# Attention over edges on one core: message sums one turn later, and five slots for the turned products of the initial rows

## The chip, the core and the metric

The kernel runs on one core of a Trainium2 chip. The metric is the device time of one execution in microseconds (us), lower is better. Engines are named as in the profile: PE is TensorE, PEld its weight loads, DVE VectorE, ACT ScalarE, POOL GpSimd, SP SyncE, whose queue issues most transfers.

## The reference, cut to what matters

A graph network of four sublayers on 3125 nodes of 128 features and 50000 edges, sorted by their target `dst`. The change is in the second sublayer, three rounds of this attention with 3 heads of 128:

```python
edge_features = jnp.concatenate([h[dst_idx], h[src_idx] * dir_w, dir_w, lower_adj_feat], axis=-1)
edge_attr = edge_features @ W_ee + b_ee
h_cur = h
for i in range(NUM_LAYERS):            # 3
    residual = h_cur @ W_res + b_res if i == 0 else h_cur
    h_t = _transformer_conv(h_cur, src_idx, dst_idx, edge_attr, ...)
    h_cur = jax.nn.relu(h_t + residual)
return jnp.concatenate([h, h_cur], axis=-1) @ W_ctr + b_ctr

# _transformer_conv
q, k, v = x @ Wq + bq, x @ Wk + bk, x @ Wv + bv        # each (n, H, C)
e = e_attr @ We + be
alpha = (q[dst] * (k[src] + e)).sum(-1) / sqrt(C)
w = softmax of alpha over the edges of one dst
out = segment_sum((v[src] + e) * w, dst).mean over heads
return out + x @ Ws + bs
```

## The kernel before, in words

The nodes are cut into 75 windows (`NW`) of 42, and a window's edges fit in 768 places (`S`), 6 tiles (`T`) of 128. The weight matrices are folded, so that only gathered rows are needed: of an edge, the source's current features x, the product dx of the source's initial features and the edge's scalar `dir_w`, and 21 geometric values. The buffer `y` (five slots, `U` = `WC` = 5) holds them for five windows at a time, one slot a window. A turn of the pipeline handles one window w, on every engine in an order written out by hand, with semaphores between them. Five windows make a chunk, whose outputs are computed together. There are three layers `l` of 75 turns, with a short drain at the end of each.

What each engine does in turn w:

- **GpSimd** (`gather`) fetches the rows of a window in six indirect transfers, one a tile (L2282). For window g it waits for the sums of g-5, which free the slot of `y`, and for the indices `src` of g; ahead of the third transfer for the scores of g-3; ahead of the fifth for the turned features T1 of g-2.
- **VectorE** (`turn`) writes the indices of w+4 (L2733), forms dx of w+1 in place (`weigh`, L2704), its masks (`mask`, L2709 and L2713), the denominator of w-1, the maximum of w's scores (L2719), a chunk's outputs, and splits the turned sums of w-2 (`split_sums`, L2739 and L2741).
- **TensorE** (`turn`) computes the scores of w (`scores`: geometry L2331, mask L2337, and products with turned rows L2346), turns the weights of w-1 (`turn_weights`, L2354), turns the features of w+1 (`turn_features`, L2319: 12 tiles in three groups T0, T1, T2 in the first layer, where dx is turned too; 6 tiles in two groups later), does the chunk's products that fall into the turn (`outputs` L2393 to L2402, `keys` L2424, `geometry` L2437), multiplies weights with rows for the message sums of w-1 (`sums`, L2362), and turns the sums of w-2 (`turn_sums`, L2381).
- **ScalarE** (`turn`) copies the turned weights of w-1 (`copy_weights` into `pT`, L2580), the turned features of w+1 (`copy_features` into `yT`, L2566), takes the exponentials of w (L2573), and copies the sums of w-1 (`copy_sums` into `agr`, L2588).
- **SyncE** (`sp_turn`) loads geometry, keys and queries of w+4 behind the sums of w-1 (`sp_load`), and stores what a finished chunk gives to the next layer.

The turned dx is the same in all layers. So the first layer stores it (`sp_store_dx`), and the second and third load it (`sp_load_dx`) instead of turning it again. Both go through the second half of `yT`, which has three slots of [x | dx]; `p`, `pT` and `agr` have three slots as well, used as `SLOT` = (0, 1, 0, 1, 2). The load of window w+2 waits for the scores of w, which read the same slot. The sums of w-1 wait for a copy that ScalarE makes in the same turn:

```python
def sums(w, u):
    pe.wait_ge(pT_ok.sem, pT_ok.of(w, "P"))
```

Of the kernel before, what the change touches and what calls it, by code (L numbers as in the profile page):

```python
# [19 lines left out]
NW = -(-N // WN)  # L20
NP = NW * WN
WH = WN * H
T = 6
# [2058 lines left out]
def attention_windows(k, l, h0, x, outT, sb, sem, steps, hop, before):  # L2082
# [14 lines left out]
    SLOT_OF = (2, 3, 0, 1, 4)  # L2097
# [6 lines left out]
    yT = sb("yT", [D, 3, 2, S])  # L2104
# [14 lines left out]
    if l == 0:  # L2119
        cleared, deg_in, has_ok = sem("cleared"), sem("deg_in"), sem("has_ok")  # L2120
    if queries:
# [21 lines left out]
    in_, dx_moved = ([sem(f"{n}{u}", shared=True) for u in range(U)] for n in ("in", "dx"))  # L2143
    in_base, dx_base = 96 * (NW // U) * l, 16 * (NW // U) * l
# [8 lines left out]
    yT_ok = steps("yT_ok", [f"T{n}" for n in TURNS], U, NW)  # L2153
# [15 lines left out]
    def started(w, n):  # L2169
        return not isinstance(w, int) or w >= n  # L2170

# [10 lines left out]
    def sp_load(sp, w, u):  # L2182
# [3 lines left out]
        for v in range(V):  # L2186
# [6 lines left out]
                     qs_from[bass.ds(w, 1), :, :].rearrange("w k n -> (w k) n")).then_inc(in_[u], 16)  # L2193

    def sp_store_dx(sp, w, u):
        sp.wait_ge(yT_ok.sem, yT_ok.of(w, "T2"))
        sp.dma_start(d["dxT"][bass.ds(w, 1), :, :].rearrange("w f s -> (w f) s"), yT[:, SLOT[u], 1, :]).then_inc(dx_moved[u], 16)
# [37 lines left out]
    def loads(sp, us):  # L2235
        for u in us:
            sp_load(sp, u, u)
            if l and u < 2:
                sp_load_dx(sp, u, u)
# [8 lines left out]
    def last_rows(sp):  # L2248
        if l == 0:
            for u in range(U):  # L2250
                sp.wait_ge(dx_moved[u], 16 * (NW // U))
# [15 lines left out]
    def gpsimd(pool):  # L2267
        def gather(w, u):
# [26 lines left out]
    def tensor(pe):  # L2295
# [27 lines left out]
        def scores(w, u, i):  # L2323
            pe.wait_ge(in_[u], (i + 1) * 96 + in_base)
# [1876 lines left out]
```

## Time and profile before

| | |
|---|---|
| median of 3 runs | 4450.94 us (4449.16 to 4452.38) |
| the profiled execution's own time | 4455.03 us |
| its span | 4453.2 us |
| PE busy | 3466.8 us (78%) |
| PEld busy | 2072.9 us (47%) |
| DVE busy | 1820.2 us (41%) |
| POOL busy | 1814.0 us (41%) |
| ACT busy | 1431.7 us (32%) |
| DMA | 675.29 MB, mean 152 GB/s |
| the three attention layers | about 1305 to 3680 us of the span |

Times in the profile are counted from the span's start. "Idle before" is the time that an engine stood still just ahead of a group's instructions, and "<-" names what ended it. "issue" is a wait for nothing that the profile shows, "remote" a signal whose sender it does not tell.

### The profile page before, as it was taken

How to read it: one execution, taken by the hardware profiler on the slowest of the kernel's cores; microseconds unless marked ns; L12 is line 12 of the kernel's file. 1: busy time of each engine (PE TensorE's matmuls, PEld its weight loads, DVE VectorE, ACT ScalarE, POOL GpSimd, SP SyncE). 2: the span in 40 equal slices, each digit the busy share in tenths (PEclk: the TensorE clock that was granted, in tenths of full speed). 3: DMA queues.
4: the chain of work that ended last, by engine and by line, in shares of the span. 5: the costliest groups of instructions: out<-in, count | busy, mean ns of one | idle time of the engine just before them, and what ended most of it. 6: DMA issues, size and time to landing. Idle time of an engine off the chain costs nothing. (4 is left out here: it accounts for less than half of the span.)

```text
span 4453.2 us, 82389 instructions
## 1 busy us (share of the span) xinstructions
PE 3466.8 (78%) x22381; PEld 2072.9 (47%) x22381; DVE 1820.2 (41%) x5369; ACT 1431.7 (32%) x3483; POOL 1814.0 (41%) x1907
## 2 busy tenths in 40 slices
PE   4888888875757887777677777757777777999998
PEld 2555555553534454444344444434433444555564
DVE  4566665556643333333333333323333333244222
ACT  3444444442343333333123222312222223122122
POOL 2444444430044555654565566456666540000000
PEclk8999999997978999999789989978888888999999
DMA  5666665546554555554666666656666654553223
GB/s 135 173 174 175 178 178 157 145 124 175 154 159 121 138 134 133 136 135 119 166 175 171 174 176 174 161 156 159 164 162 165 160 132 155 179 179 129 70 86 132
DMA packets 716528, 675.29 MB, mean 152 GB/s; under 512 B 382359, under 2 KB 542945, under 8 KB 716117
## 3 DMA queue, kind: packets, MB, share of 16 engines
q1 hardware_dynamic: 622598, 466.26, 36.4%
q0 software_dynamic: 77008, 200.24, 17.5%
q10 hardware_dynamic: 16768, 6.91, 0.6%
q8 instruction: 76, 1.25, 0.1%
q14 instruction: 78, 0.64, 0.0%
HBM read 530.84 MB, written 142.28 MB: 151 GB/s over the span
## 5 line engine op out<-in xcount | busy, mean ns | idle before, releaser
L2282 POOL DMA_INDIRECT l_y<-s_lrows,l_src x1344 | 1355.8, 1009 | 990.7 <-issue 345.8
L2362 PE MATMUL ps<-l_y,aw_pT 128*63 128x277 f32 x2700 | 439.7, 469 | 256.1 <-ACT aw_pT L2580 250.6
L3393 PE MATMUL ps<-nl_adj,nl_table 126*128 126x504 bf16 (+1 forms) x3150 | 630.1, 356 | 2.3 <-DVE nl_table L3628 2.3
L2346 PE MATMUL ps<-aw_yT,aw_qt 128*63 128x384 f32 x1800 | 375.5, 526 | 151.1 <-DMA aw_yT<-s_dxT 76.1
L987 POOL DMA_INDIRECT em_gs<-s_rows,em_idx x400 | 390.7, 977 | 175.6 <-issue 99.6
L3393 PEld LDWEIGHTS ps<-nl_adj,nl_table 126*128 126x128 bf16 x3150 | 301.3, 96 | 297.7 <-issue 3.2
L2739 DVE COPY aw_axd<-ps 128x252 f32<-128x252 f32 x225 | 94.6, 420 | 842.5 <-remote 471.8
L2319 PE MATMUL ps<-ident,l_y 128*128 128x128 f32 x1800 | 284.5, 294 | 146.5 <-issue 85.7
L2362 PEld LDWEIGHTS ps<-l_y,aw_pT 128*63 128x63 f32 x2700 | 196.8, 154 | 431.3 <-ACT aw_pT L2580 281.5
L2566 ACT ACTIVATE aw_yT<-ps 128x512 f32<-128x512 f32 (+1 forms) x525 | 261.6, 536 | 254.6 <-remote 127.8
L2580 ACT ACTIVATE aw_pT<-ps 128x381 f32<-128x381 f32 x225 | 109.7, 487 | 723.5 <-remote 523.9
L2319 PEld LDWEIGHTS ps<-ident,l_y 128*128 128x128 f32 x1800 | 223.8, 152 | 195.8 <-issue 127.0
L2719 DVE TENSOR_REDUCE aw_mx<-ps 127x1 f32<-127x384 f32 x225 | 124.4, 553 | 387.8 <-remote 338.2
L2588 ACT ACTIVATE aw_agr<-ps,aw_inv 127x277 f32<-127x277 f32 x225 | 110.6, 492 | 483.7 <-remote 181.2
L1095 ACT ACTIVATE em_a<-ps,ei_bias 128x512 f32<-128x512 f32 x200 | 137.4, 687 | 385.0 <-PE ps L1049 212.6
L2346 PEld LDWEIGHTS ps<-aw_yT,aw_qt 128*63 128x63 f32 x1800 | 107.9, 147 | 269.6 <-DMA aw_yT<-s_dxT 99.2
L2704 DVE TENSOR_TENSOR l_y<-l_y 128x768 f32<-128x768 f32 x225 | 212.4, 944 | 33.2 <-issue 24.0
L1051 PE MATMUL ps<-em_a,ei_aw 128*128 128x512 f32 x200 | 118.6, 677 | 124.8 <-ACT em_a L1095 124.3
L1178 DVE COPY em_a<-ps 104x128 f32<-104x128 f32 x100 | 29.2, 292 | 345.8 <-remote 259.9
L1236 DVE TENSOR_SCALAR em_oh_key<-ei_iota_key,em_key 128x546 bf16<-128x546 int16 x450 | 169.2, 376 | 0.0
L983 POOL COPY em_idx<-idx_all 128x8 int32 x100 | 18.8, 188 | 353.9 <-DVE em_t L1182 298.0
L1095 ACT ACTIVATE em_h<-ps,ei_bias 128x512 f32<-128x512 f32 x200 | 136.4, 682 | 56.7 <-PE ps L1049 19.7
(381 smaller groups left out, 6005.4 us busy)
## 6 DMA issues: line engine op xcount, KB each, us to landing
nl_adj<-s_adj SPq DMA_DIRECT2D x20, 3100.8 KB
aw_yT<-s_dxT SPq DMA_DIRECT2D x150, 384.0 KB
aw_geoS<-s_geoS SPq DMA_DIRECT2D x450, 94.5 KB
nl_adj<-s_adj SPq DMA_DIRECT2D x15, 2325.6 KB
ws_msg<-s_msg SPq DMA_DIRECT2D x75, 384.0 KB, 3.9
s_dxT<-aw_yT SPq DMA_DIRECT2D x75, 384.0 KB
aw_qt<-s_qt SPq DMA_DIRECT2D x225, 126.0 KB
s_msg<-em_msg SPq DMA_DIRECT2D x100, 256.0 KB
```

Source lines behind the costliest of these rows:

```text
L987: pool.indirect_dma_start(out=gs[:, u, j, :], out_offset=None, in_=d["rows0"], in_offset=bass.IndirectOffsetOnAxis(ap=slot[:, u, 2 * j:2 * ...
L1051: nc.tensor.matmul(k.ps[:, AB, :], aw2[:, :], a1[:, b, :], start=True, stop=True).then_inc(early.sem, 1)
L1095: nc.scalar.activation(to[:, u % 2, :], k.ps[:, bank, :], ACT.Silu, bias=bias[:, col:col + 1]).then_inc(act_.sem, 1)
L1236: nc.vector.tensor_scalar(oh_key[:, o, j, :], iota_key[:, :], key[:, v, q:q + 1], None, ALU.is_equal).then_inc(s, 1)
L2282: pool.indirect_dma_start(out=y[:, u, j, 0:W], out_offset=None, in_=table, in_offset=bass.IndirectOffsetOnAxis(ap=src[:, u, j:j + 1], axis ...
L2319: m = nc.tensor.transpose(k.ps[:, FEATURES[n], q * 128:(q + 1) * 128], y[:, u, j, what * D:(what + 1) * D], k.ident[:, :])
L2346: m = nc.tensor.matmul(rows_(v), qt[:, u, v, t, :], yT[:, SLOT[u], t, v * HS:(v + 1) * HS], start=False, stop=t == 1)
L2362: m = nc.tensor.matmul(k.ps[64 * v:64 * v + HW, SUM, 0:SW], pT[:, SLOT[u], j, 64 * v:64 * v + HW], y[:, u, v * TH + j, 0:SW], start=j == 0 ...
L2566: nc.scalar.activation(yT[:, SLOT[u], :, :].rearrange("p t s -> p (t s)")[:, n * 512:n * 512 + size], k.ps[:, FEATURES[n], 0:size], ACT.Co ...
L2704: nc.vector.tensor_tensor(y[:, u, :, D:2 * D], y[:, u, :, W - D:W], bc(y[:, u, :, G0:G0 + 1], [128, T, D]), ALU.mult).then_inc(ready.sem, 1)
L2719: nc.vector.tensor_reduce(mx[:, u:u + 1], k.ps[0:M, SCORE[u], 0:HS], AX.X, ALU.max).then_inc(s, 1)
L3393: m = nc.tensor.matmul(k.ps[:, bank(i, p), 0:cols * WN], source[:, p, q, b, :], adj[:, a % 2, 0:cols, b * WN:(b + 1) * WN], start=b == 0 a ...
```

## The change

Three things change.

1. The chunk's products, the message sums (and their copy) and all behind them on TensorE, ScalarE, VectorE and in SyncE's stores move one turn later: at turn w the kernel sums the messages of w-2 and turns the sums of w-3. The slot of `y` is therefore freed one turn later. GpSimd's inner gates become the scores of g-2 and T1 of g-1.
2. dx gets a buffer of its own, `dxT`, with five slots. `yT` keeps x alone. In the first layer ScalarE's copy T1, 512 columns across the border of x and dx, is split in two copies of 256 (T1 and X1), and T2 goes to `dxT`; before it overwrites a slot it waits for the store of five windows before. `SLOT_OF` goes.
3. In the second and third layer the load of dxT becomes the last transfer of `sp_load`, four windows ahead, and counts in the same semaphore `in_` (112 instead of 96 a window). `sp_load_dx` and its wait for the scores go.

Each layer's drain does the sums and turned sums that the last turn leaves.

```diff
+    LOADS = 96 if l == 0 else 112
-    yT = sb("yT", [D, 3, 2, S])
+    yT, dxT = sb("yT", [D, 3, S]), sb("dxT", [D, U, S])
...
+    def before_(w, u, i):
+        return w - 1, (u - 1) % U, i - (u == 0)
...
@@ sp_load
+        if l:
+            sp.dma_start(dxT[:, u, :], d["dxT"][bass.ds(w, 1), :, :].rearrange("w f s -> (w f) s")).then_inc(in_[u], 16)
...
-    def sp_load_dx(sp, w, u):
-        if started(w, 2):
-            sp.wait_ge(scored.sem, scored.of(w - 2, "S"))
-        sp.dma_start(yT[:, SLOT[u], 1, :], d["dxT"][bass.ds(w, 1), :, :].rearrange("w f s -> (w f) s")).then_inc(dx_moved[u], 16)
...
@@ sp_turn
         if l == 0:
             sp_store_dx(sp, w, u)
-        elif not (isinstance(w, int) and w + 2 >= NW):
-            sp_load_dx(sp, w + 2, (u + 2) % U)
         if started(w, 1) and not (isinstance(w, int) and w + U - 1 >= NW):
             sp_load(sp, w + U - 1, (u - 1) % U)
+        w, u, i = before_(w, u, i)
...
@@ gather
                 if started(w, U) and j == 2:
-                    pool.wait_ge(scored.sem, scored.of(w - 3, "S"))
+                    pool.wait_ge(scored.sem, scored.of(w - 2, "S"))
...
                 if started(w, U) and j == 4:
-                    pool.wait_ge(turned.sem, turned.of(w - 2, "T1"))
+                    pool.wait_ge(turned.sem, turned.of(w - 1, "T1"))
...
@@ scores
-            for t in range(2):
+            for t, of in enumerate((yT[:, SLOT[u], :], dxT[:, u, :])):
                 if t == 0 or l == 0:
                     pe.wait_ge(yT_ok.sem, yT_ok.of(w, f"T{t + 1}"))
-                else:
-                    pe.wait_ge(dx_moved[u], (i + 1) * 16 + dx_base)
...
@@ tensor: turn
-            if u == 2 and started(w, U + 2):
-                outputs(i - 1)
-            if queries and started(w, U + 3):
-                if u == 4:
-                    keys(i - 1, 0)
-                if u == 0:
-                    keys(i - 2, 2)
-                if u == 1:
-                    geometry(i - 2, 1)
             if started(w, 1):
-                sums(w - 1, (u - 1) % U)
+                message_sums(*before_(w, u, i))
...
+            if started(w, 1):
+                turned_sums(*before_(w, u, i))
+
+        def message_sums(w, u, i):
+            if u == 2 and started(w, U + 2):
+                outputs(i - 1)
+            if queries and started(w, U + 3):
+                if u == 4:
+                    keys(i - 1, 0)
+                if u == 0:
+                    keys(i - 2, 2)
+                if u == 1:
+                    geometry(i - 2, 1)
+            if started(w, 1):
+                sums(w - 1, (u - 1) % U)
+
+        def turned_sums(w, u, i):
             if started(w, 2):
                 turn_sums(w - 2, (u - 2) % U, i if u >= 2 else i - 1)
...
@@ scalar: copy_features
-            size = 512 if l == 0 or n == 0 else S - 512
...
-            if l == 0 and n == 1 and started(w, 5 if u == 4 else 2):
-                act.sem_inc(hop["act"], 1)
-                act.wait_ge(dx_moved[SLOT_OF[u]], (i + 1) * 16 if u in (2, 3) else i * 16)
...
+            if n < 2:
+                size = (512, S - 512)[n]
+                nc.scalar.activation(yT[:, SLOT[u], n * 512:n * 512 + size], k.ps[:, FEATURES[n], 0:size], ACT.Copy).then_inc(yT_ok.sem, 1)
+            if l == 0 and n == 1:
+                if started(w, U):
+                    act.sem_inc(hop["act"], 1)
+                    act.wait_ge(dx_out[u], i * 16)
+                nc.scalar.activation(dxT[:, u, 0:1024 - S], k.ps[:, FEATURES[n], S - 512:512], ACT.Copy).then_inc(yT_ok.sem, 1)
+            if n == 2:
+                nc.scalar.activation(dxT[:, u, 1024 - S:S], k.ps[:, FEATURES[n], 0:512], ACT.Copy).then_inc(yT_ok.sem, 1)
```

ScalarE's and VectorE's turns are split in the same way (`message_sums` and `chunk_copies`; `chunk_outputs` and `parts`), each called with `before_(w, u, i)`.

## Rows read from the trace of the kernel before

**Rows 1.** Windows view of the three attention layers: length, busy us (x instructions), clock, DMA share, GB/s
```profile
1400.00:2030.00 630.00, 509.94 (x3372) 302.79 (x3373) 223.70 (x712) 237.29 (x554) 374.93 (x372) 0.94 0.51 135
2170.00:2830.00 660.00, 499.55 (x3131) 276.82 (x3128) 234.78 (x742) 193.39 (x511) 401.58 (x393) 0.90 0.65 173
2990.00:3630.00 640.00, 464.89 (x2950) 256.99 (x2947) 213.47 (x705) 150.88 (x390) 390.69 (x393) 0.86 0.61 163
```

**Rows 2.** Groups of the page: busy, mean ns | idle before, what ended it
```profile
L2282 POOL DMA_INDIRECT l_y<-s_lrows,l_src x1344 | 1355.8, 1009 | 990.7 <-issue 345.8
L2362 PE MATMUL ps<-l_y,aw_pT 128*63 128x277 f32 x2700 | 439.7, 469 | 256.1 <-ACT aw_pT L2580 250.6
...
L2346 PE MATMUL ps<-aw_yT,aw_qt 128*63 128x384 f32 x1800 | 375.5, 526 | 151.1 <-DMA aw_yT<-s_dxT 76.1
```

**Rows 3.** TensorE's waits, 1400 to 2030 us (first layer): total us, times, longest
```profile
PE ps L2346 <- ACT aw_yT L2566: 52.8, 35, 3.3
...
PE ps L2362 <- ACT aw_pT L2580: 5.7, 4, 2.6
```

**Rows 4.** TensorE's waits, 2170 to 2830 us (second layer)
```profile
PE ps L2346 <- DMA aw_yT<-s_dxT: 64.8, 26, 6.0
```

**Rows 5.** TensorE's waits, 2990 to 3630 us (third layer)
```profile
PE ps L2362 <- ACT aw_pT L2580: 170.1, 42, 7.1
```

**Rows 6.** The gathers' line, what ended GpSimd's idle time before them (us, times)
```profile
  PE ps L2346: 102.8, 39
...
  DVE l_src L2733: 85.1, 39
  DMA s_lrows<-aw_rows: 75.2, 2
```

**Rows 7.** Waits of the whole run
```profile
PE ps L2362 <- ACT aw_pT L2580: 250.6, 80, 7.1
```

**Rows 8.** Timeline of two turns of the third layer: start us, length us, engine
```profile
3328.63 0.87 ACT L2566 ACTIVATE aw_yT<-ps 128x512 f32<-128x512 f32 x2
...
3328.87 0.94 POOL L2282 DMA_INDIRECT l_y<-s_lrows,l_src  x1 [2.59 <-remote]
...
3332.13 0.49 ACT L2588 ACTIVATE aw_agr<-ps,aw_inv 127x277 f32<-127x277 f32 x1 [2.07 <-PE ps L2362]
...
3332.62 0.95 POOL L2282 DMA_INDIRECT l_y<-s_lrows,l_src  x1 [0.30 <-issue]
...
3333.22 2.23 PE L2346 MATMUL ps<-aw_yT,aw_qt 128*63 128x384 f32 x8
3333.29 0.94 DVE L2704 TENSOR_TENSOR l_y<-l_y 128x768 f32<-128x768 f32 x1
...
3335.38 0.95 POOL L2282 DMA_INDIRECT l_y<-s_lrows,l_src  x1 [0.30 <-issue]
...
3335.76 0.82 PE L2319 MATMUL ps<-ident,l_y 128*128 128x128 f32 x6
...
3337.77 0.56 DVE L2719 TENSOR_REDUCE aw_mx<-ps 127x1 f32<-127x384 f32 x1 [2.77 <-remote]
3337.92 0.49 ACT L2580 ACTIVATE aw_pT<-ps 128x381 f32<-128x381 f32 x1 [5.29 <-remote]
...
3338.30 0.87 ACT L2566 ACTIVATE aw_yT<-ps 128x512 f32<-128x512 f32 x2
...
3338.46 1.62 PE L2362 MATMUL ps<-l_y,aw_pT 128*63 128x277 f32 x12 [1.88 <-ACT aw_pT L2580]
...
3340.93 1.46 PE L2346 MATMUL ps<-aw_yT,aw_qt 128*63 128x384 f32 x8
...
3342.99 0.96 DVE L2704 TENSOR_TENSOR l_y<-l_y 128x768 f32<-128x768 f32 x1 [0.16 <-issue]
```

**Rows 9.** Timeline near the third layer's end, where no gathers are left
```profile
3656.41 1.46 PE L2346 MATMUL ps<-aw_yT,aw_qt 128*63 128x384 f32 x8
...
3662.22 1.13 PE L2346 MATMUL ps<-aw_yT,aw_qt 128*63 128x384 f32 x6
```

More of the change, by code:

```diff
@@ L2120, in attention_windows @@
         cleared, deg_in, has_ok = sem("cleared"), sem("deg_in"), sem("has_ok")
+        dx_out = [sem(f"dx_out{u}") for u in range(U)]
     if queries:
@@ L2142, in attention_windows @@
         weights2 = [(w_ctr[:, :, :], d["W_ctr"].rearrange("(t p) f -> p t f", p=D)), (b_ctr[:, :], d["b_ctr"])]
-    in_, dx_moved = ([sem(f"{n}{u}", shared=True) for u in range(U)] for n in ("in", "dx"))
-    in_base, dx_base = 96 * (NW // U) * l, 16 * (NW // U) * l
+    in_ = [sem(f"in{u}", shared=True) for u in range(U)]
+    in_base = (96 * l + 16 * max(l - 1, 0)) * (NW // U)
     rows_in, rows_base = k.rows_in, list(k.rows_base)
@@ L2152, in attention_windows @@
     mixed_out = steps("mixed_out", ["OUT"], 2, NWC)
-    yT_ok = steps("yT_ok", [f"T{n}" for n in TURNS], U, NW)
+    yT_ok = steps("yT_ok", ["T0", "X1", "T1", "T2"] if l == 0 else ["T0", "T1"], U, NW)
     pT_ok = steps("pT_ok", ["P"], U, NW)
@@ L2193, in sp_load @@
                      qs_from[bass.ds(w, 1), :, :].rearrange("w k n -> (w k) n")).then_inc(in_[u], 16)
+        if l:
+            sp.dma_start(dxT[:, u, :], d["dxT"][bass.ds(w, 1), :, :].rearrange("w f s -> (w f) s")).then_inc(in_[u], 16)
     def sp_store_dx(sp, w, u):
         sp.wait_ge(yT_ok.sem, yT_ok.of(w, "T2"))
[L2197 to L2202 removed]
+        sp.dma_start(d["dxT"][bass.ds(w, 1), :, :].rearrange("w f s -> (w f) s"), dxT[:, u, :]).then_inc(dx_out[u], 16)
     def sp_store_rows(sp, c):
@@ L2237, in loads @@
             sp_load(sp, u, u)
-            if l and u < 2:
-                sp_load_dx(sp, u, u)
     def sync(sp):
@@ L2527, in tensor @@
         turn_weights(NW - 1, U - 1)
+        message_sums(NW - 1, U - 1, NWC - 1)
+        turned_sums(NW - 1, U - 1, NWC - 1)
         pe.wait_ge(yT_ok.sem, yT_ok.of(NW - 1, f"T{TURNS[-1]}"))
@@ L2620, in turn, with message_sums @@
             exponentials(w, u)
+            if started(w, 1):
+                message_sums(*before_(w, u, i))
+            if not last and l == 0:
+                copy_features(w + 1, (u + 1) % U, 2, i if u < U - 1 else i + 1)
+            if started(w, 1):
+                chunk_copies(*before_(w, u, i))
+        def message_sums(w, u, i):
             if queries and started(w, U + 3):
@@ L2629, in turn, with chunk_copies @@
                 copy_sums(w - 1, (u - 1) % U)
-            if not last and l == 0:
-                copy_features(w + 1, (u + 1) % U, 2, i if u < U - 1 else i + 1)
+        def chunk_copies(w, u, i):
             if queries and started(w, U + 3):
@@ L2659, in scalar @@
         copy_weights(NW - 1, U - 1)
+        message_sums(NW - 1, U - 1, NWC - 1)
+        chunk_copies(NW - 1, U - 1, NWC - 1)
         if queries:
@@ L2801, in turn @@
             maximum(w, u)
-            if u == 2 and started(w, U + 2):
-                outputs(i - 1)
+            if started(w, 1):
+                chunk_outputs(*before_(w, u, i))
             if isinstance(w, int) and w == 0:
@@ L2808, in turn, with chunk_outputs, parts @@
                     mix_queries(n)
+            if started(w, 1):
+                parts(*before_(w, u, i))
+        def chunk_outputs(w, u, i):
+            if u == 2 and started(w, U + 2):
+                outputs(i - 1)
+        def parts(w, u, i):
             if started(w, 2):
@@ L2833, in vector @@
         denominator(NW - 1, U - 1)
+        chunk_outputs(NW - 1, U - 1, NWC - 1)
+        parts(NW - 1, U - 1, NWC - 1)
         split_sums(NW - 2, U - 2)
```

11 lines of the change are left out of this document (4 added, 7 removed).

## Prediction

> **What bounds the kernel now.** The change lies in attention alone, so I read that stage first. The windows view of its three layers gives TensorE busy 510 of 630 us, 500 of 660 and 465 of 640, VectorE 213 to 235, ScalarE 151 to 237: no engine is full, and the granted clock falls from 0.94 to 0.86 as TensorE gets idler [rows 1]. A turn handles one window and issues six gathers, so 372 gathers in 630 us are 10.2 us a turn, and 393 are 10.1 us in the second layer and 9.8 in the third. The page's groups name what lies in them: the message sums wait 256.1 us, 250.6 of it for ScalarE's copy of the turned weights, and the scores 151.1 us, 76.1 of it for the load of dxT [rows 2]. By layer, TensorE's waits differ: in the first for ScalarE's copies of features (52.8 us), hardly for turned weights (5.7) [rows 3]; in the second most for dxT (64.8) [rows 4]; in the third for turned weights, 170.1 us in 42 waits [rows 5].
>
> TensorE is only half the story. GpSimd issues six gathers a turn: 1355.8 us busy and 345.8 us of "issue" over 1344 gathers are 1.27 us each, 7.6 us a turn [rows 2]. Its own gates cost it more: the 990.7 us of idle less 345.8 of issue and 75.2 at the layers' starts are 569.7, or 2.5 us a turn; 85.1 of them are for l_src and 102.8 for scores, much of the rest for signals whose sender the view does not name [rows 2, 6]. 7.6 + 2.5 is the turn. And where no gathers are left, at the end of the third layer, two scoring groups stand 3662.22 - 3656.41 = 5.8 us apart [rows 9]. So GpSimd's six gathers and its gates set the pace, and TensorE's waits count as far as they make those gates open late.
>
> The timeline of two turns shows how [rows 8]. GpSimd waits at its third gather for the scores; at 3337.77 they are released (VectorE's maximum starts then, ScalarE's weight copy at 3337.92). TensorE starts the sums at 3338.46, behind that copy, and comes to the next products with yT at 3340.93. The signals of scores, turned weights and features all come late: the features' transposes end at 3335.76 + 0.82 = 3336.58, yet the copy of the weights turned before them starts only at 3337.92, and the scores are released 1.4 us after GpSimd's last gather has ended (3335.38 + 0.95). That delay I cannot explain; I take it as given that it survives the change.
>
> **The change part by part.**
>
> *Sums one turn later.* At turn w TensorE now multiplies the weights of w-2, copied in ScalarE's previous turn. The wait behind that copy goes. The sums (1.62 us) and all that stands between them and the next products with yT are then done while TensorE waits. What is late next is ScalarE's copy of the features, which ends at 3338.30 + 0.87 = 3339.17 instead of the products starting at 3340.93: 1.76 us won in this turn, and 3333.22 - (3328.63 + 0.87) = 3.72 us in the one before, whose sums ran at the slower clock [rows 8]. The run has 80 such waits, 250.6 us [rows 7]: 80 x 1.76 = 141 us is the lower bound of what TensorE's order gains, 250.6 the upper, since a wait gives no more than itself.
>
> *Five slots for the turned products.* In layers two and three the dxT load (75 times in each) leaves its place ahead of the other loads, where it waits for a score, and becomes the last of a window's loads, four windows ahead instead of two. The 76.1 us of TensorE's wait for it go [rows 2]; SyncE issues the same number of transfers and loses one wait a turn. Bounds 0 and 76.1 us.
>
> *GpSimd's gates.* The gather of window g starts behind the sums of g-5, which now come in turn g-3 instead of g-4; the inner gates go from scores(g-3) and turned(g-2) to scores(g-2) and turned(g-1). Relative to TensorE's turn nothing moves, only the window's number, so the gates stay. One goes: l_src of g is written in VectorE's turn g-4, now a turn before it is needed. Bounds 0 and 85.1 us [rows 6]; since another gate may simply take over, I count 0 and keep the rest for the range.
>
> *The lead of the gathers.* This is the price. The four gathers from 3328.87 to 3332.62 + 0.95 = 3333.57 fetch the window that VectorE weighs at 3342.99, 9.4 us later; after the change they fetch the one weighed at 3333.29 [rows 8]. So the rows would be 0.3 us late at the issue's end, plus their landing, which no row shows. Behind that weighing VectorE has 2.77 us of idle before the next maximum [rows 8], and TensorE's transposes of the same rows start at 3335.76, 2.2 us after the last issue's end: a landing under 2.2 us is hidden. I take it as hidden, at 0; at 4 us it would cost 1.8 us in each turn of two layers, 270 us, the other bound. The Trainium skill speaks against the change here (DMA: Bandwidth & Descriptors, "Anatomy of one DMA — SWDGE (gpsimd) path"): it puts a fixed 2.0 us on every transfer that GpSimd issues, plus bytes/436 GB/s, an estimate of 2.3 us for 128 rows of 1 KB counted from the issue. By it the rows land at 3332.62 + 2.3 = 3334.9, 1.6 us after the weighing wants them and 0.9 ahead of the transposes, which is hidden too but with little to spare; no row of this trace times the landing.
>
> *Loads behind the sums.* SyncE's loads for g wait for the sums of g-5 as well, so they too come one turn later, but still two turns ahead of VectorE's weighing, which waits for all of them, the dxT load now included; at 9.8 us a turn I take 0. The stores of rows, queries and geometry follow one turn later on SyncE's queue; each layer only needs them at its end. The X1 copy splits a 512-column copy in the first layer in two: the third layer's pair of 512 and 256 columns takes 0.87 us, so 75 extra copies of some 0.3 to 0.4 us are about 26 us on a ScalarE that is busy 237 of 630 us there [rows 1, 8]: hidden; 26 us if that cover is gone.
>
> *Drain.* Each layer ends one turn deeper: the sums and ScalarE's copy of them are 1.62 + 0.49 = 2.1 us, their turning and splitting, not in the rows, I take as at most as much again. 2 to 4 us three times, +10 us [rows 8].
>
> **The sum.** TensorE's order frees 141 + 76 = 217 us at the lower bound and 327 at the upper. Not all of it opens GpSimd's gates earlier: the scores then come about 2 us earlier into a gather burst, and the trace shows signals that reach the others only when the burst is over. I take 60% of the lower bound, 130 us (0.6 us of GpSimd's 2.5 us a turn), and add the drain's 10: -120 us. The profiled execution took 4455.03 us around a span of 4453.2, 4.1 above the median 4450.94. 4455.0 - 120 - 4.1 = 4331, so 4330 us.
>
> **The rivals.**
>
> *The gates hold the pace.* If signals pass only in GpSimd's pauses, each turn still has one pause of the same length and stays at 7.6 + 2.2 to 2.5 us, whatever TensorE does in it. For it: the release 1.4 us after a burst's end [rows 8]. Against it: the sums' signal passes in mid-burst at 3331.8 (ScalarE's aw_agr copy starts at 3332.13, between two gathers) [rows 8], and the scores move to about that place. Time 4451 + 10 = 4461 us where no gate opens earlier, 4440 where a quarter of the l_src gate (21 us) is won.
>
> *Full release.* If the earlier scores keep GpSimd from pausing at all, a turn falls towards 8 us, TensorE's busy time being 7.1 to 8.2 us a turn [rows 1]. Half of the 570 us of gates would be 285: 4165 us. Against it: all three layers have late signals, and the first gains from none of the two edits on TensorE (5.7 us of that wait in 62 turns) [rows 3].
>
> *Rows come late.* Slower: gathers have lost a turn of lead, so whatever delays a gate now delays VectorE's weighing, then the maximum, the exponentials and TensorE. It decides where a gather lands later than 2.2 us after the last issue's end. At 1 us too late in half the turns, 0.5 x 225 = 112 us, against the 10 us of drain and some 50 us still won: 4451 + 112 + 10 - 50 = 4523 us. For it: the DMA share is already 0.61 to 0.65 in two layers [rows 1]; against it, no turn of the third layer's sample waits for rows now, and the lead left is just enough.
>
> **How the numbers follow.** Forecast case 0.52 (own range 4270 to 4400), gates hold 0.16, full release 0.16, rows late 0.16. What a measurement of this kernel can tell from no change is about 0.2%, 9 us. Faster by more: forecast and full release wholly, and a fifth of "gates hold", 0.71; within: 0.11; slower: rows late and a little of the gates' drain, 0.18. The range takes in both upper rivals' near ends: 4200 to 4465, leaving about 0.08 below and 0.12 above.
>
> **What would show it.** Right: the sums' wait for aw_pT near 0, no wait for dxT, TensorE waiting for aw_yT at the scores instead, no gate on l_src, GpSimd's idle down from 990.7 to about 860, the clock of the third layer above 0.86. Wrong: VectorE's weighing or TensorE's transposes waiting for the gathers (rows late); or GpSimd's unnamed waits at their 288 us or more with the same turn (gates hold). The largest uncertainty is the unexplained lateness of TensorE's signals.

## The result and the profile after

The change makes the kernel slower. On one chip, 8 executions each: before 4451.66 us (4447.76 to 4461.99), after 4519.29 us (4502.70 to 4535.27). The ratio is 1.0147, 95% interval 1.0124 to 1.0169: +68 us where 120 us less was forecast. The time lies outside the stated range of 4200 to 4465 us. A second measurement on another chip gave 1.013 [1.0108, 1.0151]. The profiled execution took 4503.18 us (span 4501.4), 48 us more than the profiled one before. All but one of the changed kernel's other executions are slower than it, so the profile accounts for 48 of the 68 us.

The page's groups of the kernel after, as in [rows 2] (busy, mean ns | idle before, what ended it), with the weighing, the maximum and ScalarE's weight copy beside them:

```profile
L2280 POOL DMA_INDIRECT l_y<-s_lrows,l_src x1344 | 1320.7, 983 | 1073.8 <-issue 341.9
L2317 PE MATMUL ps<-ident,l_y 128*128 128x128 f32 x1800 | 310.8, 311 | 423.9 <-DMA l_y<-s_lrows,l_src 240.4
...
L2724 DVE TENSOR_TENSOR l_y<-l_y 128x768 f32<-128x768 f32 x225 | 214.5, 953 | 607.7 <-DMA l_y<-s_lrows,l_src 318.2
...
L2358 PE MATMUL ps<-l_y,aw_pT 128*63 128x277 f32 x2700 | 423.9, 454 | 0.9 <-issue 0.9
...
L2342 PE MATMUL ps<-aw_dxT,aw_qt 128*63 128x384 f32 x900 | 201.9, 531 | 44.9 <-ACT aw_dxT L2577 29.5
...
L2342 PE MATMUL ps<-aw_yT,aw_qt 128*63 128x384 f32 x900 | 201.9, 532 | 10.8 <-ACT aw_yT L2570 9.2
```

The weighing and the transposes in the page of the kernel before, which [rows 2] leave out:

```profile
L2319 PE MATMUL ps<-ident,l_y 128*128 128x128 f32 x1800 | 284.5, 294 | 146.5 <-issue 85.7
L2704 DVE TENSOR_TENSOR l_y<-l_y 128x768 f32<-128x768 f32 x225 | 212.4, 944 | 33.2 <-issue 24.0
```

On TensorE the change did what it says: the message sums (L2358) wait 0.9 us instead of 256.1, and the products wait 55.7 us instead of 151.1, none of it for the dxT load. A part of that load's wait moved to the geometry product, the first that waits for a window's loads:

```profile
L2329 PE MATMUL ps<-aw_geoS,aw_qs 126*63 126x384 bf16 x450 | 102.2, 449 | 68.6 <-issue 33.0 <-DMA aw_dxT<-s_dxT 24.0 <-ACT aw_p L2583 11.5
```

The idle time came back in two places, TensorE's transposes (L2317, 423.9 us instead of 146.5) and VectorE's weighing (L2724, 607.7 instead of 33.2), more than half of each for gathered rows. GpSimd's line shows where the loss lies: busy and idle are now 1320.7 + 1073.8 = 2394.5 us, before 1355.8 + 990.7 = 2346.5 [rows 2], and the difference, 48.0 us, is that of the two profiled executions. So all of it is in the attention layers: 83.1 us more of idle time, 35.1 less of busy time. What ended GpSimd's idle time, and who waited for the gathers (us, times):

```profile
  issue: 341.9, 1090
  remote: 291.0, 128
  PE ps L2358: 199.0, 37
  DVE l_src L2753: 86.4, 42
  DMA s_lrows<-aw_rows: 75.9, 2
  PE ps L2342: 73.4, 38
...
who waited for it (us, times):
  DVE l_y L2724: 468.2, 104
  PE ps L2317: 282.6, 118
```

The same two kinds of the kernel before, which [rows 6] leave out:

```profile
  remote: 288.3, 133
...
  PE ps L2362: 89.4, 25
```

The gate on the sums holds GpSimd for 199.0 us instead of 89.4; the gate on `l_src` still costs 86.4, where the forecast let it go [rows 6]. All gates together (without issue and the waits for the last layer's rows) are 655.9 us in 252 waits; before they were 569.7 in 241. Before, nobody on VectorE waited for a gather.

**The starts of the layers.** A good part of the sums' gate is no turn of the steady pipeline. In each layer GpSimd fills the five slots of `y` with thirty gathers and then stands at the gate for the sums of window 0, which now come a turn later. The three waits before:

```profile
1356.47 0.94 POOL L2282 DMA_INDIRECT l_y<-s_lrows,l_src  x1 [20.99 <-PE ps L2362]
...
2162.19 0.94 POOL L2282 DMA_INDIRECT l_y<-s_lrows,l_src  x1 [16.98 <-PE ps L2362]
...
2955.73 0.94 POOL L2282 DMA_INDIRECT l_y<-s_lrows,l_src  x1 [12.66 <-PE ps L2362]
```

and after:

```profile
1363.68 0.95 POOL L2280 DMA_INDIRECT l_y<-s_lrows,l_src  x1 [30.99 <-PE ps L2358]
...
2192.08 0.94 POOL L2280 DMA_INDIRECT l_y<-s_lrows,l_src  x1 [24.94 <-PE ps L2358]
...
2987.87 0.95 POOL L2280 DMA_INDIRECT l_y<-s_lrows,l_src  x1 [16.33 <-PE ps L2358]
```

They are 50.6 us before and 72.3 after, so 21.6 of the 48 us are lost there. The other waits for sums are 38.8 us before and 126.7 after. The windows view, as [rows 1]:

```profile
1400.00:2030.00 630.00, 500.76 (x3254) 295.35 (x3252) 220.84 (x689) 231.37 (x595) 357.43 (x361) 0.93 0.49 131
2170.00:2830.00 660.00, 500.94 (x3125) 285.73 (x3125) 240.52 (x757) 192.82 (x508) 376.92 (x380) 0.90 0.65 172
2990.00:3630.00 640.00, 477.64 (x2875) 264.92 (x2873) 209.71 (x685) 148.31 (x384) 371.15 (x383) 0.86 0.60 161
```

361, 380 and 383 gathers stand in the stretches that held 372, 393 and 393. The second stretch misleads: after the change it takes in the wait that ends at 2192.08. From the gather behind that wait to the layer's last gather, the timelines give 709.0, 707.3 and 690.7 us before, 726.4, 703.2 and 703.9 after, over 70 turns each: 0.25 us a turn more in the first layer, nothing in the second, 0.19 in the third. The granted clock of the stretches is the same within 0.01, so it does not explain these 48 us. Over the whole execution it is 0.905 here and 0.895 to 0.904 in the kernel's other executions; whether that goes with their longer times as cause or as effect is not shown.

The timeline of the third layer, as [rows 8], shows the two places where rows are waited for (start, length, engine):

```profile
3299.51 0.94 POOL L2280 DMA_INDIRECT l_y<-s_lrows,l_src  x1 [0.30 <-issue]
3302.40 0.95 POOL L2280 DMA_INDIRECT l_y<-s_lrows,l_src  x1 [1.95 <-DVE l_src L2753]
3302.45 0.96 DVE L2724 TENSOR_TENSOR l_y<-l_y 128x768 f32<-128x768 f32 x1 [0.24 <-DMA l_y<-s_lrows,l_src]
...
3308.67 0.95 POOL L2280 DMA_INDIRECT l_y<-s_lrows,l_src  x1 [0.30 <-issue]
...
3312.16 0.95 POOL L2280 DMA_INDIRECT l_y<-s_lrows,l_src  x1 [2.55 <-remote]
3312.72 0.96 DVE L2724 TENSOR_TENSOR l_y<-l_y 128x768 f32<-128x768 f32 x1 [0.36 <-DMA l_y<-s_lrows,l_src]
3312.82 0.47 PE L2317 MATMUL ps<-ident,l_y 128*128 128x128 f32 x1 [2.10 <-DMA l_y<-s_lrows,l_src]
```

The weighing starts 3302.45 - (3299.51 + 0.94) = 2.0 us after the end of the last gather's issue, and in the next turn 3312.72 - (3308.67 + 0.95) = 3.1 us after it; before it was 9.4 us in the turn shown. Over the 80 weighings whose wait the trace puts down to these rows, the use begins 2.50 us (least) and 3.12 us (median) after the start of the window's last gather, so some 2.2 us after its end at the median. The rows are used as they land. And GpSimd has a pause of 1.95 or 2.55 us at a gate here, as before.

### The profile page after: what moved, and what is told of

Read it like the earlier page. It is cut to its first block and busy times, and to the rows that moved or that the text cites. A ratio compares the mean times of both kernels' runs of the same rounds, so it can differ in the third digit from the quotient of the medians.

```text
span 4501.4 us, 82557 instructions
## 1 busy us (share of the span) xinstructions
PE 3513.9 (78%) x22381; PEld 2106.8 (47%) x22381; DVE 1828.5 (41%) x5369; ACT 1436.0 (32%) x3558; POOL 1781.2 (40%) x1907
## 5 line engine op out<-in xcount | busy, mean ns | idle before, releaser
L2280 POOL DMA_INDIRECT l_y<-s_lrows,l_src x1344 | 1320.7, 983 | 1073.8 <-issue 341.9
L2317 PE MATMUL ps<-ident,l_y 128*128 128x128 f32 x1800 | 310.8, 311 | 423.9 <-DMA l_y<-s_lrows,l_src 240.4
L2317 PEld LDWEIGHTS ps<-ident,l_y 128*128 128x128 f32 x1800 | 226.0, 157 | 508.5 <-issue 324.4
L2724 DVE TENSOR_TENSOR l_y<-l_y 128x768 f32<-128x768 f32 x225 | 214.5, 953 | 607.7 <-DMA l_y<-s_lrows,l_src 318.2
L2358 PE MATMUL ps<-l_y,aw_pT 128*63 128x277 f32 x2700 | 423.9, 454 | 0.9 <-issue 0.9
L2570 ACT ACTIVATE aw_yT<-ps 128x512 f32<-128x512 f32 x450 | 200.6, 489 | 243.7 <-remote 99.5
L2358 PEld LDWEIGHTS ps<-l_y,aw_pT 128*63 128x63 f32 x2700 | 195.0, 152 | 166.9 <-issue 99.8
L2342 PE MATMUL ps<-aw_dxT,aw_qt 128*63 128x384 f32 x900 | 201.9, 531 | 44.9 <-ACT aw_dxT L2577 29.5
L2342 PE MATMUL ps<-aw_yT,aw_qt 128*63 128x384 f32 x900 | 201.9, 532 | 10.8 <-ACT aw_yT L2570 9.2
L2583 ACT ACTIVATE aw_p<-ps,aw_neg 127x384 f32<-127x384 f32 x225 | 132.3, 588 | 184.9 <-issue 57.3
```

Of the source, the lines that this page charges most:

```text
L2280: pool.indirect_dma_start(out=y[:, u, j, 0:W], out_offset=None, in_=table, in_offset=bass.IndirectOffsetOnAxis(ap=src[:, u, j:j + 1], axis ...
L2317: m = nc.tensor.transpose(k.ps[:, FEATURES[n], q * 128:(q + 1) * 128], y[:, u, j, what * D:(what + 1) * D], k.ident[:, :])
L2342: m = nc.tensor.matmul(rows_(v), qt[:, u, v, t, :], of[:, v * HS:(v + 1) * HS], start=False, stop=t == 1)
L2358: m = nc.tensor.matmul(k.ps[64 * v:64 * v + HW, SUM, 0:SW], pT[:, SLOT[u], j, 64 * v:64 * v + HW], y[:, u, v * TH + j, 0:SW], start=j == 0 ...
L2570: nc.scalar.activation(yT[:, SLOT[u], n * 512:n * 512 + size], k.ps[:, FEATURES[n], 0:size], ACT.Copy).then_inc(yT_ok.sem, 1)
L2583: nc.scalar.activation(p[:, SLOT[u], :], k.ps[0:M, SCORE[u], 0:HS], ACT.Exp, bias=neg[:, u:u + 1], scale=SCALE, accum_out=den[:, u:u + 1]) ...
```

## The experiments

18 kernels ran, each beside the kernel before on the same chip. Those chips are faster than the one of the two profiles above: the kernel before takes 4402 to 4411 us there, not 4452, and the gathers' line begins at 1281 to 1293 us of the span instead of 1305.5, behind work that no edit touches. So the ratios compare fairly, but a sum from an experiment's profile set against [rows 2] is off by up to some 45 us; an expectation in microseconds is to be read as its ratio to 4452 us. A profile is one execution, and not always a typical one (said where it matters).

The theories that the expectations name: A, the gathers have lost their lead; B, GpSimd's own work plus one pause a turn is the bound; C, slots or depth cost by themselves; D (signals between the engines pass badly while gathers are issued back to back, so a break in the burst helps), E (the gates matter by where they place the gathers in TensorE's turn) and F (the price of closed gates alone) came later. Lead is used for the time between a gather's issue and the use of its rows; a closed gate is a wait of GpSimd that its signal had not yet reached when it came to it.

### Taking the change apart

**e1_dx_slots**: only the five slots and the early load of dxT; sums and gates stay as before.

```diff
     def before_(w, u, i):
-        return w - 1, (u - 1) % U, i - (u == 0)
+        return w, u, i
```

(and the calls for the last window, the drain and the two gates put back).

> The changed kernel without the later sums: dxT has its five slots and is loaded four windows ahead, everything else stands in the turns of before and the gates are those of before. Theory A (the loss is the lead that the gathers lose by the later sums): no loss here, and the wait for dxT of the kernel before, 76.1 us, is won in part: 4400 to 4450 us. Theory B (GpSimd's burst and its pause set the pace whatever TensorE waits for): 4445 to 4460 us. Theory C (the five slots themselves cost, by the later landing of dxT or by the extra copy): 4480 to 4520 us.

Measured: 0.9985 [0.9969, 1.0001]. Taking away the 76.1 us of waits for dxT, with the extra copies that it costs, gains 0.15%, 7 us, no more than the noise. Theory C is out.

**e3_late_gates**: the kernel before with only the two inner gates one window later.

```diff
-                    pool.wait_ge(scored.sem, scored.of(w - 3, "S"))
+                    pool.wait_ge(scored.sem, scored.of(w - 2, "S"))
...
-                    pool.wait_ge(turned.sem, turned.of(w - 2, "T1"))
+                    pool.wait_ge(turned.sem, turned.of(w - 1, "T1"))
```

> The kernel before with only the two inner gates of the changed one (scores of g-2, T1 of g-1): four of six gathers of a window come one turn later, and sums, slots and loads stay as before. Theory A: the lead is lost as in the changed kernel, and nothing is won for it: 4520 to 4600 us, with VectorE's weighing waiting for the gathered rows. Theory B: the rhythm of GpSimd is the same, 4445 to 4465 us. If the loss of the changed kernel came from the later sums' gate and not from the inner gates, also 4445 to 4465.

Measured: 1.0121 [1.0101, 1.0141], with 288.5 us of VectorE's weighing and 161.7 us of TensorE's transposes waiting for rows. With TensorE's order untouched, most of the change's loss is there. Late rows may not be all of it: GpSimd's closed gates also rose, to 647.5 us. Theory B's 4445 to 4465 us, at most 1.003, is wrong here.

**e2_loose_gates**: the changed kernel with the two inner gates put back, so that of the gates only the one on the sums is a turn later.

> The changed kernel with GpSimd's two inner gates as before (scores of g-3, T1 of g-2), which are long open when the later sums let a gather start, so only the sums' gate is left. Theory A: the rows land up to 2 to 3 us earlier after the turn's start, a good part of the loss of 68 us is won back: 4450 to 4490 us. Theory B: GpSimd no longer pauses inside a gather, only ahead of one; if each pause costs about 2.5 us whatever its place, 4500 to 4530 us; if the pause is what lets TensorE's late signals through, slower than 4530.

Measured: 1.0213 [1.0184, 1.0241], worse than the change itself, where theory A expected most of the loss back. GpSimd now waits ahead of the first of six gathers, most of all for the sums:

```profile
  PE ps L2358: 372.2, 81
  issue: 349.7, 1142
  DVE l_src L2753: 159.1, 68
  remote: 98.5, 42
```

**e5_sums_first**: the changed kernel with the sums of w-2 at the head of TensorE's turn, ahead of the scores of w. **e6_sums_first_loose**: the same with the inner gates put back.

```diff
         def turn(w, u, i):
...
+            if started(w, 2):
+                sums(w - 2, (u - 2) % U)
             scores(w, u, i)
```

> The changed kernel with the message sums of w-2 as the first work of TensorE's turn w, ahead of its scores, instead of behind the feature transposes; gates as in the changed kernel. The sums then no longer stand behind transposes that wait for gathered rows, and the slot comes free about half a turn earlier. Theory A with the inner gates holding the last four gathers: the rows land no earlier, 4490 to 4530 us. Theory A with the sums' gate holding them (GpSimd's wait for sums rose from 89 to 199 us in the profile): 4440 to 4490 us. Theory B: 4500 to 4530.

> The changed kernel, but with the message sums of the window two behind at the head of TensorE's turn, ahead of the scores, and GpSimd's inner gates as before (scores three behind, turned rows two behind): the sums are still taken from weights copied a turn ago, but the gathers get back most of the turn of lead that they lost. Theory A (the loss is the lead of the gathers): most of the 1.5% goes, ratio 0.997 to 1.006, and hardly a wait of VectorE's weighing or TensorE's transposes for the gathers is left. Rival C (the deeper schedule itself, one more window in flight and a longer drain, costs it): ratio 1.010 or more with the gathers early.

Measured: e5 1.0132 [1.0106, 1.0157]; e6 1.0188 [1.0156, 1.022]. In e5 VectorE's weighing waits 962.3 us for rows in 178 waits, twice as long as in the changed kernel, and the loss is no larger. In e6 it waits only 7.7 us, and there is a loss all the same: 1.0188 by the median, 1.0097 (4453.00 us) for the profiled execution, the fastest of its six. So waits for rows are no measure of the loss, and my theory that the rows' lead is the whole cause is not borne out. It is not a clean test, though. The page shows that this order brings a wait of its own, for the place that ScalarE's copy of the last sums still reads:

```profile
L2358 PE MATMUL ps<-l_y,aw_pT 128*63 128x277 f32 x2700 | 476.4, 499 | 328.1 <-ACT aw_agr L2600 171.1 <-issue 157.1
```

**after_again**: the changed kernel once more.

> The changed kernel again, beside the three others on one chip. Both theories expect the ratio already measured, 1.0147, within 0.003; it is the ruler for the others.

Measured: 1.013 [1.0108, 1.0151]. Its three waits at the layers' starts are 30.78, 24.58 and 17.16 us, as in the first profile.

### What a gate costs

**e7_no_inner_gates**: the kernel before without the two inner gates. Nothing on GpSimd waits more often, it may only run further ahead.

```diff
-                if started(w, U) and j == 2:
+                if False:
...
-                if started(w, U) and j == 4:
+                if False:
```

> The kernel before, without GpSimd's two inner gates (the wait for scores at the third gather, for turned rows at the fifth); only the sums' gate and the gate on l_src are left. Theory A expects no loss, since the gathers keep their lead: ratio 0.995 to 1.004. Theory D (a turn's one pause is worst ahead of the first gather, because the burst of six then runs over the signals of TensorE's turn; the version with loose gates lost 0.7% more than the changed kernel): ratio 1.008 or more, with the pause of about 2.5 us ahead of the first gather.

Measured: 1.0422 [1.0393, 1.045] (1.032 for the profiled execution), the worst of all, with next to no wait for rows (2.8 us on VectorE). So gathers as early as can be are no help either. Two of its waits on GpSimd (us, times, longest) say where it went:

```profile
POOL l_y L2282 <- PE ps L2362: 457.5, 90, 20.5
...
POOL l_y L2282 <- DVE l_src L2733: 160.4, 69, 4.2
```

Fewer waits than before (163 with the 4 of another kind, against 241), but of 3.8 us each instead of 2.4. The two gates that are left, met early, hold GpSimd longer (625.5 us) than the four of before (569.7), though the chip is faster; why is not shown.

**e4_pool_delay**: the kernel before with one fill of a 128 x 512 buffer by GpSimd behind every window's six gathers. (In this and all kernels with fills two of the kernel's helper semaphores are merged, `hop["dve"] = hop["act"]`; e4 bounds what that can cost.)

```diff
+            pool.wait_ge(spare_ok.sem, spare_ok.of(w - 1, "M"))
+            pool.sem_inc(hop["pool"], 1)
+            pool.memset(spare[:, :], 0.0).then_inc(spare_ok.sem, 1)
```

> The kernel before, with one fill of a 128 x 512 buffer by GpSimd behind the six gathers of every window (225 in all), nothing else touched. Theory B (GpSimd's own work plus one pause a turn sets the pace, whatever TensorE does in the turn): all of the fill is paid, 225 times its length, so 0.5 us each gives about +110 us (ratio 1.025) and 1 us each +225 us (1.05); the pauses keep their sum of about 507 us. Rival (a chain through TensorE, ScalarE and VectorE sets the pace and GpSimd only follows it through its gates): the fill lies in the pause of 2.1 to 2.7 us and costs nothing, ratio within 0.003 of 1, and the pauses shrink by the fill's sum.

Measured: 0.9977 [0.9961, 0.9994]. 121.9 us of added work cost nothing and perhaps gained 0.2%. Theory B, that GpSimd's own work plus a fixed pause is the bound (and with it my reading of "7.6 + 2.5 is the turn"), is wrong: it expected 1.025. The pause shrinks by what is put into it.

That led to three fills a window, behind the second, fourth and sixth gather: in the kernel before (**e8_breaks_before**), the changed one (**e9_breaks_after**), the one without inner gates (**e10_breaks_no_gates**), and there with all three behind the sixth (**e11_lump_no_gates**).

```diff
+                for n, at in enumerate(FILLS):          # (1, 3, 5); e11: (5, 5, 5)
+                    if at == j:
+                        pool.wait_ge(spare_ok.sem, spare_ok.of(w, f"M{n}") - 1)
+                        pool.sem_inc(hop["pool"], 1)
+                        pool.memset(spare[:, :], 0.0).then_inc(spare_ok.sem, 1)
```

> The kernel before, with a fill of 128 x 512 (0.54 us each, as measured) by GpSimd behind the second, fourth and sixth gather of each window: 675 fills, 365 us of them and about 265 us more from the gap that a fill leaves (0.16 us and the 0.30 us of issue saved). Theory D (signals between the engines pass badly while gathers are issued back to back, so a break in the burst lets the turn go on): no loss or a gain, ratio 0.985 to 1.000, since the added time lies in the pauses. Rival B (GpSimd's own work plus a fixed pause sets the pace): +365 us, ratio 1.08; half-way values would say that both hold.

> The changed kernel with the same three fills a window. Theory D: the breaks help here as they do in the kernel before or more, ratio 0.990 to 1.008 instead of 1.013. Theory A (the rows' lead alone costs the 1.3%): a later last gather costs lead, so the ratio rises, to 1.02 or more.

> The kernel before without GpSimd's two inner gates (ratio 1.042 as measured), with a fill behind the second, fourth and sixth gather. Theory D: breaks give back most of what the inner gates gave, ratio 1.00 to 1.015. Rival E (the gates matter as a phase, since they place the gathers' traffic and the buffer's release in TensorE's turn, not as breaks): ratio stays at 1.03 to 1.05 or rises with the fills.

> The control for the one above: the same kernel without inner gates, with the same three fills, all of them behind the sixth gather, so the burst of six stays whole and GpSimd's work is equal. Theory D: little or nothing comes back, ratio 1.03 to 1.045, at least 0.015 above the version with the fills spread. Rival E or B: the two are equal within 0.005.

Measured: e8 0.9808 [0.9789, 0.9827], e9 1.0135 [1.0114, 1.0157], e10 1.0063 [1.0039, 1.0087], e11 1.0039 [1.0024, 1.0053]. More work on GpSimd makes the kernel before 85 us faster (4321.31 against 4405.90 us), and faster than both kernels. GpSimd's groups in e8:

```profile
L2286 POOL DMA_INDIRECT l_y<-s_lrows,l_src x1344 | 1358.0, 1010 | 510.2 <-issue 262.4 <-remote 89.5 <-DMA s_lrows<-aw_rows 71.9
...
L2293 POOL MEMSET aw_spare<- 128x512 f32 x672 | 366.9, 546 | 0.3
```

Against [rows 2] the idle time is 480.5 us less (990.7 to 510.2), part of it by the faster chip. On one chip it is 366.9 us of fills and a gain of 85, so about 450 us of idle time, an estimate. What is left of the gates, from the gathers' line:

```profile
  remote: 89.5, 84
...
  DVE l_src L2745: 19.1, 15
  PE ps L2358: 16.5, 14
  PE ps L2374: 6.7, 4
```

With the 3.4 us of two small kinds that is 135 us in 121 waits, where the kernel before has 570 in 241. Theory D, as far as it says that the break within the burst counts, is not borne out: it expected 1.03 or more of e11, and e11, with the burst whole, is as good as e10. (That signals pass badly while gathers are issued back to back is borne out, in the last section.) Theory E's 1.03 to 1.05 for e10 is wrong too. e11 has the fewest closed gates of all (77.2 us in 100 waits), but its weighing waits 256.9 us for rows, and it is still slower than the kernel before.

**e16_short_fills** (before, the same three places, 128 x 16) and **e17_six_fills** (before, behind every gather, 128 x 256) part the break from its time.

> The kernel before with three fills a window at the same places, but of 128 x 16 elements instead of 128 x 512, so 675 breaks with hardly any time in them (about 0.1 us each). If the break itself is what helps: 0.978 to 0.985, as with the long fills (0.9808). If it is the time (GpSimd comes later to gates that open late in any case): 0.993 to 1.000.

> The kernel before with a fill of 128 x 256 behind every gather, six a window: about 0.3 us each, so the fills' time is about the same 1.6 us a window in twice as many breaks. If the time counts: 0.978 to 0.985. If the break counts: further down, to 0.975 or less. If a gather's issue after a fill costs more than it saves, above 0.985.

Measured: e16 1.0053 [1.0034, 1.0071] with 87.4 us of fills; e17 0.9843 [0.9819, 0.9866] with 442.2 us of them. The time counts, not the mere break: three breaks of 0.13 us lose half a per cent (outside both expectations), the fills of some 1.6 to 2 us a window gain 1.6 to 1.9%, in three pieces or six.

### The parts of the change with cheap gates

The same three fills in the parts of the change: with the slots alone (**e12_breaks_slots**, e1 with fills), with the late inner gates alone (**e14_breaks_late_gates**, e3 with fills), in the change with the old inner gates (**e15_breaks_loose**, e2 with fills) and with the sums first (**e13_breaks_sums_first**, e6 with fills).

> Only the five slots and early loads of dxT (ratio 0.9985 alone), with the three fills a window (0.9808 alone). If TensorE's waits count once GpSimd's gates are cheap, the two add or more: 0.970 to 0.979. If slots are worth nothing in any case: 0.979 to 0.983.

> The kernel before with only the two inner gates one window later (1.0121 alone), with the three fills. Theory A (lead: rows needed 2 us after their issue, whatever else is free): 1.005 to 1.015, the same as the changed kernel with fills (1.0135), with VectorE waiting for rows some 300 to 500 us. Theory F (the price of closed gates alone): near 0.98 to 0.99, as the kernel before with fills.

> The changed kernel with the old inner gates (1.0213 alone), with the three fills; only the sums' gate is a turn late, and the rows' lead with it. Theory A: 1.008 to 1.018, VectorE and TensorE waiting for rows. Theory F: 0.98 to 0.995.

> The changed kernel with the sums of two windows back at the head of TensorE's turn and the inner gates as before (1.0188 alone), with the three fills. If closed gates made its loss: back to 0.975 to 0.990, since its rows come early. If the deeper schedule costs by itself: 1.005 to 1.015.

| | without fills | with fills | with fills, against e8 |
|---|---|---|---|
| before | 1 | 0.9808 (e8) | |
| slots alone | 0.9985 (e1) | 0.9825 [0.9796, 0.9855] (e12) | +0.2% |
| late inner gates alone | 1.0121 (e3) | 0.9901 [0.9874, 0.9928] (e14) | +0.9% |
| shift, old inner gates | 1.0213 (e2) | 1.0052 [1.003, 1.0074] (e15) | +2.5% |
| the whole change | 1.0147, 1.013 | 1.0135 (e9) | +3.3% |
| shift, sums first, old gates | 1.0188 (e6) | 1.0145 [1.0111, 1.0179] (e13) | +3.4% |

With the gates cheap the parts add up within the intervals: 0.9 for the inner gates and 2.5 for the shift against the 3.3 of the whole. Without fills they overlap (1.2 and 2.1 against 1.5 or 1.3). The gathers' lines fit with a late inner gate moving GpSimd's pause from the sums' gate into the burst: the sums' gate is 372.2 us in e2 and 199.0 in the changed kernel, the unnamed waits 98.5 and 291.0. The table also says that neither of two plain stories is enough. Late rows (theory A, which expected 1.005 to 1.015 of e14 and 1.008 to 1.018 of e15): e14 has VectorE wait for them 426.0 us in 157 waits and loses 0.9%; e15 has it wait 232.9 us and loses 2.5%. Closed gates alone (theory F, 0.98 to 0.99 and 0.98 to 0.995): it fits e14 at its edge, but not e15. What sets the shift apart from the late inner gates is the gate on the sums, which frees the slot of `y`. The gathers' lines of e8, e9 and e15 have it at 6.7 us (above) and at

```profile
  PE ps L2370: 148.9, 36
```

and

```profile
  PE ps L2370: 159.8, 46
```

3.5 to 4.1 us a wait; e14 has it at 3.0 us. The fills, which make the other gates cheaper, don't reach it. It does not need late rows either: in e13 VectorE waits 3.2 us for rows, and GpSimd 258.5 us in 104 waits for the sums, though that order has the wait for ScalarE's copy in it (193.7 us). Of e15's 159.8 us, 37.2 are the three starts of the layers. That the late slot is what costs 2.5% is the likeliest reading, not shown: in e2 and e15 SyncE's loads, which wait for the same sums, and the chunk's outputs are a turn later as well, and no kernel moved these alone.

## Why the prediction was wrong

Two costs put at 0 and one gain put at 130 us failed. The experiments size both costs, each by itself; of the gain they test the smaller part.

- **The lead: "I take it as hidden, at 0".** The forecast allowed a landing of 2.2 us after the last issue's end. The rows were seen used 2.0 and 3.1 us after it in the two turns shown, and some 2.2 at the median of the weighings that waited, so the limit sat in the middle of what came. 104 waits of the weighing (468.2 us) and 118 of the transposes (282.6 us) are put down to the gathers (the page, which counts more narrowly, has 318.2 and 240.4). The late inner gates that take this lead away cost 1.21% alone (e3), some 53 us, and 0.9% with fills (e14). The rival "rows come late" gave 4523 us, the measurement is 4519.29. That nearness is luck: its sum has 112 us for late rows and 50 us won on TensorE, and no run shows either (e5 has the most waits for rows and no larger loss, e1 no gain). By the Trainium skill's 2.0 us for a transfer that GpSimd issues (DMA: Bandwidth & Descriptors, "Anatomy of one DMA — SWDGE (gpsimd) path"), the rows were to land at an estimated 2.3 us from the issue; no use that waited for them came before 2.50 us, so the rule pointed the right way and the measured figure is longer.
- **"Relative to TensorE's turn nothing moves, only the window's number, so the gates stay."** Also put at 0, and wrong for the sums' gate: 89.4 to 199.0 us, and 372.2 where it stands alone (e2, 1.0213). The window number is the point. With five slots in a ring, a slot that comes back a turn later leaves the gathers of the next window one turn less in which to be issued and to land. The part of it that is plainest has no term in the sum, which looked at the layers' ends (+10 us) and not at their starts: GpSimd stands 21.6 us longer there.
- **"One goes: l_src."** It stayed, 85.1 to 86.4 us. Counted at 0 in the sum, so without harm.
- **TensorE's order, 217 us freed and 60% of it, 130 us, taken as gain.** The waits went, as said (0.9 us left ahead of the sums, none for dxT in the products), and no gain is to be seen. e1 shows it for dxT by itself: 76.1 us of waits, ratio 0.9985. For the sums' 141 us no run has the later sums without the later slot, so that this part was worth nothing is argued and not shown. [rows 2, 6] had the hint: GpSimd idle 570 us at gates, and TensorE's waits largely the other side of the same loop; a wait in a closed loop is not time that can be added up and taken off.
- **A signal said to pass "between two gathers".** ScalarE's copy starts at 3332.13, while a gather is being issued (3331.37 to 3332.32). So the forecast's own trace had a signal of TensorE that passed inside a burst, 0.3 us after the sums ended, next to others that came late; what tells them apart stays open.
- **"7.6 + 2.5 is the turn"** was a true sum with a false reading. e4 adds 122 us of work to GpSimd for nothing, e8 adds 367 and gains 85. The pause is not a fixed price on top of the work.
- **Clock, loads behind the sums, X1 copies, drain**: the clock of the third layer stayed 0.86, where above it was to show the forecast right. The other terms were not measured one by one. e1 contains the X1 copies and the early dxT loads and shows that together with the wait they save they are worth nothing; the loads behind the later sums are in e2.

What stays open: why signals of TensorE's finished work reach the others late while GpSimd works through a burst, and so why time spent in a fill is better than time spent at the gate. A sixth slot of `y`, which would take the ring's limit away and leave the new order alone, was not tried; it is the test that would part the late slot from the rest of the shift.

## What to carry to other kernels

Where buffers go round in a ring, a consumer moved one turn later takes a turn from the producer: count the lead that is left (issue, landing, first use), the gate on the slot and the first time round the ring, before counting the waits that the new order removes. Waits on the engine with the most work may be the slack of a loop that is closed elsewhere; undoing one alone (e1) shows it cheaply. Before two stretches of two profiles are compared, look which phase of the work each takes in. And when an engine idles at gates in the bursts of its own work, try the opposite edit, later or slower: the fastest kernel here, 1.9% under the one before, does more work on GpSimd.

## What the runs showed of the hardware

**A signal can wait for a burst of gathers to end.** The clearest place is the start of attention in the kernel before, where GpSimd issues 24 gathers from 1305.50 to 1334.54 with gaps of 0.30 us only:

```profile
1314.60 2.77 PE L2346 MATMUL ps<-aw_yT,aw_qt 128*63 128x384 f32 x8
...
1334.54 0.94 POOL L2282 DMA_INDIRECT l_y<-s_lrows,l_src  x1 [0.30 <-issue]
1340.07 0.56 DVE L2719 TENSOR_REDUCE aw_mx<-ps 127x1 f32<-127x384 f32 x1 [11.14 <-remote]
...
1340.22 1.08 ACT L2566 ACTIVATE aw_yT<-ps 128x512 f32<-128x512 f32 x2 [25.48 <-remote]
```

The scores of window 0 end at 1314.60 + 2.77 = 1317.37. VectorE's maximum of them starts 22.7 us later, 4.6 us after the last gather's issue ended, and ScalarE stands still for 25.48 us. In e8, with a fill of 0.54 us behind every second gather, the same maximum starts 1.0 us after its scores (1302.42 against 1301.44), and GpSimd's three waits at the layers' starts are 0.36, 4.92 and 1.43 us instead of 20.99, 16.98 and 12.66. In e11, with 1.6 us of fills behind every sixth, it is 2.4 us (1303.44 against 1301.06), in e4, with 0.54 us behind every sixth, 15.5 (1319.04 against 1303.53), and in e16, with fills of 0.13 us, 22.4 (1325.35 against 1302.91). So at this place time without a gather lets the signal pass, and mere breaks of 0.13 us do not. Why is not shown, and not every signal is held [rows 8].

**GpSimd's gaps between gathers are of two kinds.** If its gate is open, the next gather starts 0.30 us after the last one ended; if not, it is mostly 1.8 us and more, whichever engine it waits for: in the kernel before 2.2 us at the mean for the unnamed signals (288.3 in 133) and for VectorE's (85.1 in 39), 2.6 for the scores (102.8 in 39). With a fill in between, the wait behind it is shorter, and so is, by less, the whole stretch from gather to gather. From e8's timeline, GpSimd alone:

```profile
3252.73 0.95 POOL L2286 DMA_INDIRECT l_y<-s_lrows,l_src  x1 [0.30 <-issue]
3253.68 0.54 POOL L2293 MEMSET aw_spare<- 128x512 f32 x1
3255.30 0.95 POOL L2286 DMA_INDIRECT l_y<-s_lrows,l_src  x1 [1.08 <-remote]
```

The stretch is 3255.30 - 3253.68 = 1.62 us, against 1.95 to 2.59 in the turns shown without fills. The cause of that floor isn't shown by any run here.
